# Another order of the first stage's work in the queues of five engines, with expert values fetched a step ahead

## The edit

Each line below names a place in an engine's queue; no operation is altered. SyncE asks for the expert values of batch b+1 at the start of step b, without the wait for the split before. GpSimd's loop has another order, and `residual` works on batch b-1 instead of b. TensorE, ScalarE and VectorE do several things some units later or earlier, and the copies of the normed x2 (`x2_high`, `x2_low`) move from unit 11 to unit 0 of the next step, so that the loops run one step longer.

```diff
 (SyncE)
             def load_values(b):
-                if b:
-                    sp.wait_ge(s["v_lo"], b)
                 sp.dma_start(t["v_full"][:, :, b * VCH:b * VCH + VCH], dr["vw"][:, :, b * VCH:b * VCH + VCH]).then_inc(s["vst_in"], 16)
             def step(b):
-                if has(b - 2):
-                    store_x2(b - 2)
+                if has(b + 1):
+                    load_values(b + 1)
                 if has(b + 3):
                     load_ctx(b + 3)
                     load_x(b + 3)
+                if has(b - 2):
+                    store_x2(b - 2)
+                if has(b + 2):
+                    stack_k(b + 2, 0)
                 if has(b):
                     maxima(b, 1)
                 if has(b + 2):
-                    stack_k(b + 2, 0)
-                if has(b):
-                    load_values(b)
+                    stack_k(b + 2, 1)
+                    stack_q(b + 2)
                 if b == B - 2:
...
-                if has(b + 2):
-                    stack_k(b + 2, 1)
-                    stack_q(b + 2)
+                if has(b - 1):
+                    store_x1(b - 1)
                 if has(b + 1):
                     maxima(b + 1, 0)
-                if has(b - 1):
-                    store_x1(b - 1)
                 if has(b):
                     load_residual(b)
...
-            for b in range(-2, B + 1):
+            for b in range(-2, B + 2):
                 step(b)
-            store_x2(B - 1)
 (GpSimd)
             for b in range(B + 1):
-                if has(b):
-                    v_split(b)
                 if has(b + 2):
                     q_low(b + 2)
                 if has(b - 1):
+                    residual(b - 1)
+                if has(b):
+                    v_split(b)
+                if has(b + 3):
+                    inverse_root(b + 3)
+                if has(b - 1):
                     inverse_root2(b - 1)
-                if has(b):
-                    residual(b)
                 if has(b + 3):
                     c_low(b + 3)
-                    inverse_root(b + 3)
 (ScalarE; its loop too runs to B + 2, as does VectorE's and TensorE's)
+                    if u == 0 and has(b - 2):
+                        x2_high(b - 2)
                     if u == 1 and has(b + 2):
+                        k_high(b + 2, 0)
                         x_copy(b + 2)
-                        k_high(b + 2, 0)
-                    if u == 3 and has(b + 2):
+                    if u == 4 and has(b + 2):
                         q_high(b + 2)
-                    if u == 3 and has(b):
+                    if u == 4 and has(b):
                         max_high(b, 1)
-                    if u == 8 and has(b + 1):
+                    if u == 9 and has(b + 1):
                         max_high(b + 1, 0)
-                    if u == 10 and has(b + 3):
+                    if u == 9 and has(b + 3):
                         c_high(b + 3)
-                    if u == 11 and has(b - 1):
-                        x2_high(b - 1)
 (VectorE)
+                    if u == 0 and has(b - 2):
+                        x2_low(b - 2)
-                    if u == 2 and has(b + 2):
+                    if u == 3 and has(b + 2):
                         q_scaled(b + 2)
-                    if u == 3 and has(b):
+                    if u == 4 and has(b - 1):
+                        attended(b - 1)
+                    if u == 4 and has(b):
                         max_low(b, 1)
                     if u == 4 and has(b + 2):
                         k_low(b + 2, 1)
-                    if u == 4 and has(b - 1):
-                        attended(b - 1)
-                    if u == 6 and has(b + 3):
+                    if u == 5 and has(b + 3):
                         stats(b + 3)
-                    if u == 8 and has(b + 1):
+                    if u == 9 and has(b + 2):
+                        values(b + 2, 1)
+                    if u == 9 and has(b + 1):
                         max_low(b + 1, 0)
-                    if u == 9 and has(b - 1):
+                    if u == 10 and has(b - 1):
                         x2_norm(b - 1)
-                    if u == 9 and has(b + 3):
+                    if u == 10 and has(b + 3):
                         norm(b + 3)
-                    if u == 10 and has(b + 2):
-                        values(b + 2, 1)
-                    if u == 11 and has(b - 1):
-                        x2_low(b - 1)
 (TensorE)
                     if u == 0 and has(b + 2):
                         k_project(b + 2, 0)
-                        x_transpose(b + 2)
-                    if u == 1 and has(b + 2):
-                        q_project(b + 2)
+                    if u == 1 and has(b + 2):
+                        x_transpose(b + 2)
-                    if u == 2 and has(b):
-                        max_transpose(b, 1)
+                    if u == 2 and has(b + 2):
+                        q_project(b + 2)
                     if u == 3 and has(b - 1):
                         weighted_transpose(b - 1)
+                    if u == 3 and has(b):
+                        max_transpose(b, 1)
-                    if u == 9 and has(b + 2):
+                    if u == 8 and has(b + 2):
                         v_project(b + 2, 2)
-                    if u == 10 and has(b - 1):
+                    if u == 11 and has(b - 1):
                         x2_transpose(b - 1)
```

## What the kernel has to compute

```python
def xcond(query, key, value, tau, delta, ...):          # 16 heads of 16
    q, k, v = heads(query @ Wq.T + bq), heads(key @ Wk.T + bk), heads(value @ Wv.T + bv)
    scores = (q @ k^T * tau + delta) / 4
    return (softmax(scores) @ v) @ Wo.T + bo
x = x + xcond(layernorm(x), ctx, ctx, tau, delta, ...)
x = x + ffn(layernorm(x), ...)      # 8 heads x 8 experts, weights v_w, o_w
```

## Baseline

| | before |
|---|---|
| time, median of 3 runs | 1578.16 us (1575.99 to 1587.44) |
| profiled execution: its time / its span | 1574.2 us / 1572.2 us |
| busy share of the span | PE 75%, DVE 58%, ACT 30%, POOL 12% |
| mean granted TensorE clock | 0.883 |
| transfers | 147.12 MB, mean 94 GB/s |

### One profiled run, no edit

The page is one execution under the profiler, slowest core; times in us unless marked ns, Lnnn a source line. Parts: engine busy times, 40 slices in busy tenths (PEclk is TensorE's granted clock), DMA queues, the critical chain, the costliest instruction groups (busy, mean ns, idle before and its releaser), DMA issues. The chain is left out here.

```text
span 1572.2 us, 24150 instructions
## 1 busy us (share of the span) xinstructions
PE 1186.1 (75%) x7888; PEld 992.1 (63%) x7888; DVE 915.7 (58%) x2148; ACT 473.0 (30%) x1139; POOL 194.5 (12%) x178
## 2 busy tenths in 40 slices
PE   3645544445544546589999999999996699999998
PEld 2534443444444445468787888878785578888887
DVE  4533333333333334376566666666664798888897
ACT  1222122222222223322332323323232444344343
POOL 4011111111111111140000000000001430000000
PEclk8877676777777778799999999999999699999999
DMA  5543333334433435301111010110103756666653
GB/s 115 87 70 70 61 70 65 68 69 74 73 73 73 73 61 123 114 31 38 30 34 32 19 36 19 31 44 19 36 20 125 281 195 221 208 225 223 228 181 130
DMA packets 148161, 147.12 MB, mean 94 GB/s; under 512 B 48364, under 2 KB 143232, under 8 KB 147072
## 3 DMA queue, kind: packets, MB, share of 16 engines
q1 hardware_dynamic: 148096, 146.27, 36.0%
HBM read 106.37 MB, written 15.65 MB: 78 GB/s over the span
## 5 line engine op out<-in xcount | busy, mean ns | idle before, releaser
L1358 PE MATMUL ps<-c_ow,c_wh 128*128 (+1 forms) x896 | 322.9, 403 | 35.6 <-DVE c_wl L1307 35.6
L1055 DVE SCALAR_TENSOR_TENSOR b_vacc<-ps,b_gate,b_vacc 112x128 f32<-112x128 f32 x896 | 246.4, 345 | 130.3 <-ACT b_vacc L956 82.6
L1359 PE MATMUL ps<-c_ow,c_wl 128*128 (+1 forms) x896 | 254.9, 284 | 0.0
L402 ACT ACTIVATE a_pf<-ps 125x448 f32<-125x448 f32 x192 | 103.8, 544 | 446.3 <-PE ps L684 446.1
L1358 PEld LDWEIGHTS ps<-c_ow,c_wh 128*128 128x128 f32 x896 | 171.9, 192 | 79.5 <-issue 37.2
L657 PE MATMUL ps<-a_kst,a_qst 114*112 114x376 f32 x256 | 80.6, 401 | 181.0 <-DVE a_nm L526 180.9
L1136 PE MATMUL ps<-v_hi,b_x2v 128*112 128x512 f32 x640 | 211.2, 399 | 0.0
L526 DVE TENSOR_REDUCE a_nm<-ps 112x2 f32<-112x750 f32 x128 | 120.1, 938 | 130.7 <-PE ps L657 130.2
L1289 ACT CAST c_wh<-ps 128x512 fp32r<-128x512 f32 x224 | 131.0, 587 | 196.7 <-DVE ps L1313 166.4
L1313 DVE TENSOR_TENSOR ps<-c_cx,c_gb 128x512 f32<-128x512 f32 x224 | 170.4, 784 | 19.3 <-DMA c_gb<-gscr 19.2
L1359 PEld LDWEIGHTS ps<-c_ow,c_wl 128*128 128x128 f32 x896 | 173.4, 194 | 0.0
(11 more groups left out here) (154 smaller groups left out, 1795.6 us busy)
## 6 DMA issues: line engine op xcount, KB each, us to landing
c_gb<-gscr SPq DMA_DIRECT2D x56, 1024.0 KB, 5.1
a_kst<-a_kh SPq DMA_DIRECT2D x64, 188.0 KB
cscr<-b_cs SPq DMA_DIRECT2D x32, 224.0 KB, 2.5
c_stage<-in_ow SPq DMA_DIRECT2D x7, 1024.0 KB, 9.0
c_cx<-cscr SPq DMA_DIRECT2D x7, 1024.0 KB, 5.8
a_cst<-in_ctxT SPq DMA_DIRECT2D x16, 376.0 KB, 3.5
a_kst<-a_kl SPq DMA_DIRECT2D x32, 188.0 KB
v_lo_full<-in_vw SPq DMA_DIRECT2D x16, 320.0 KB, 7.6
```

The source lines that it names most:

```text
L402: a.activation(pf[n % RING][:], PS[0:KC, 2 + n % 2, 0:4 * S], ACT.Exp).then_inc(s["p"], 1)
L1055: ins = v.scalar_tensor_tensor(out=vacc[:, h], in0=PS[0:S, u % 4, k * P:(k + 1) * P], scalar=gate[:, G * odd + h, e:e + 1], in1=vacc[:, h] ...
L1358: mm(PS[:, 4 + 2 * slot + i], wh[q][:, e, r], ow[:, he], start=(first and e == 0), stop=False, skip_group_check=True)
L1359: m = mm(PS[:, 4 + 2 * slot + i, 0:D], wl[q][:, e, r], ow[:, he, 0], start=False, stop=False, skip_group_check=True)
```

## Measured

| | before | after |
|---|---|---|
| time, median | 1582.23 us (4 runs, 1575.99 to 1587.44) | 1359.81 us (4 runs, 1359.2 to 1363.67) |
| profiled execution: its time / its span | 1574.2 / 1572.2 us | 1359.2 / 1357.3 us |
| busy share of the span: PE, DVE, ACT, POOL | 75, 58, 30, 12% | 86, 69, 35, 14% |
| mean granted TensorE clock | 0.883 | 0.941 |
| transfers | 147.12 MB, 94 GB/s | 147.12 MB, 108 GB/s |

The account below looks back on a forecast made before the run. It took two recurring waits for GpSimd to bound the first stage: 219 us gained over 13 steps, less 26 us given back, left 194 us, so 1578 - 194 = 1384 us, rounded to 1380 us for the clock, range 1345 to 1435.

Parts of the forecast that it names:

- Two waits for GpSimd bound the step: First stage: TensorE waits 5.29 us before the x2 transposes and 11.56 us before a scores product, of 40.2 us a step.
- All 16.9 us are on the path: First stage: removing both waits saves 16.9 us in each of 13 steps, 219 us; 23.3 us a step stay.
- A TensorE that rests less holds its higher clock longer: TensorE's clock: less rest should keep it higher, a gain counted only by rounding 1384 to 1380 us.
- 2 us a step given back: First stage: denser transfers and second-half row maxima late for unit 6 return 2 us a step, 26 us in 13.
- The strongest way to the other side: Transfer queue: maxima and stacked keys behind prefetched values cost TensorE 17 us again, 1600 us; slower by over 1%: chance 0.02.

## Looking back

### Why the prediction was right, and where its sum was not

The main cause of the measured outcome, 222 us less (ratio 0.8601): three places in two queues. GpSimd's loop no longer holds the two roots behind a late transfer, the expert values come a step ahead, and SyncE issues the first half of the stacked keys before the maxima. These three alone, with all units of the other engines as before, took 1360.55 us; the whole change took 1359.81.

- **Two waits for GpSimd bound the step, 16.9 of 40.2 us:** 5.3 us before the transposes of the normed x2 and 11.6 us before a scores product, each behind a root that GpSimd delivers late. Right as a reading of the profile: each went when its cause was taken away. With the values ahead alone the kernel took 1512.1 us and the wait of 5.3 us was gone; with GpSimd's loop alone it took 1434.94 us and the wait of 11.6 us was gone. (5.3 us was one step's wait; the mean was 4.7, 56.1 us in 12 steps.)
- **All 16.9 us are on the path, 13 steps, 219 us; 23.3 us a step stay.** This is the step that failed. With exactly these two causes removed the kernel took 1417.78 us, 159 us less and not 219, and a step took 28.4 us (340.8 / 12). A third wait lay hidden under the second: at the same place, unit 0 of the next step, TensorE needs the first half's row maxima, whose transfer sits behind sixteen others (stacked keys and queries and the second half's maxima). While GpSimd held TensorE there for 11.6 us, these landed unseen; without that, they cost 3.5 us a step (41.9 us in 12). The prediction subtracted idle times as if nothing else ended at the same moment.
- **The change as a whole nevertheless saved what the sum said**, because it also moves the first half of the keys ahead of the maxima. The prediction gave this move no gain of its own. Put back alone in the changed kernel, it cost 55 us (1415.2 us); added alone to the two removed waits, it gave 57 us (1360.55 us). That the 60 us too many in the sum and the 57 us left out of it nearly cancel is luck.
- **A TensorE that rests less holds its higher clock longer; rounded from 1384 to 1380 us.** Right in direction, too small, and not where it was expected. The two waits removed alone brought nothing: the products of twelve steps took 246.1 us busy, 243.5 in the kernel before, though the mean granted clock, which counts idle time too, rose from 0.75 to 0.84. With the keys' move they took 223.3 us at 0.94. So the hidden wait cost twice: TensorE stood still for 2.6 to 4.3 us, and then the same pair of products took 0.73 us at a granted clock of 0.50 instead of 0.45 us at 1.00.
- **2 us a step given back, 26 us,** because the second half's maxima, transposed a unit later, may arrive late. Mis-sized: the step takes 23.89 us, 0.6 us above the 23.3, so 8 us. The named wait is real, 2.1 us in each step. But the same moves take away a wait of 1.7 us a step for the scaled queries, which the kernel with unmoved units still has, and the products take 1.3 us less a step than before, mostly a return of the keys' move. That the moved units are a wash is shown by 1360.55 against 1359.81 us. These 18 us are most of the way from the forecast, 1380 us, to the measured time.
- **The strongest way to the other side: maxima and keys queue behind the prefetched values, 17 us a step.** The queue was the right place to look and the values the wrong transfer. The stacked keys and queries make the queue long, and at its worst here it cost some 4 us a step.

The transfers share one queue. In the kernel with both waits removed, the maxima needed 5.1 us from issue to the product they release; with the first keys sent earlier, 2.6 us. The Trainium skill, DMA: Bandwidth & Descriptors, "Queues, rings and completion order", says that each DMA engine consumes descriptors in ring order; the trace fits this: the transfer that took 5.1 us had sixteen ahead of it, issued in 10.1 us without a pause, and the DMA engines stayed busy for some 2.8 us after it was issued; the one that took 2.6 us had ten ahead of it, and the engines were nearly at rest when it was issued (a mean share of 0.24 in the 0.7 us behind).

Parts of this gain don't add up. The rest of the change without GpSimd's loop and the early values gained 125 us on its own (1452.19 us), these two without the rest 159 us, together 217 us. Both take away the wait before the x2 transposes, which can be gained only once. Not tried: GpSimd's loop with the keys' move and late values, so what the early fetch adds at the end is open; it added 17 us to GpSimd's loop (1434.94 to 1417.78 us) before the keys moved.

### What to carry to other kernels

An idle time that one engine causes is not yet a gain: ask what else must arrive at that same moment, and by when it would, before subtracting it. In a queue served in order, move early what is ready early: some seven microseconds of earlier issue for one group of transfers were worth 55 us over the stage, with no work removed. An operation that waits for a transfer should stand behind, not ahead of, short operations on which other engines wait: with the values still late, a short root behind their split cost TensorE 5.75 us a step. A wait can also cost more than its length, if TensorE's products run slower behind it: look at the busy time of the same products, and not at the idle time alone.

### What the hardware showed that was not expected

In the changed kernel some short operations of VectorE take about three times as long in the mean, with the same shapes. Groups on VectorE, 60 to 620 us, before and after (busy us, mean ns, idle before):

```profile
L517 DVE TENSOR_SCALAR a_x<-a_xb,a_mv,a_rstd 112x256 f32<-112x256 f32 x13 | 5.4, 412 | 60.6 <-POOL a_rstd L311 60.6
L531 DVE COPY a_nmd<-a_nm 112x16 f32<-112x16 f32 x28 | 4.9, 175 | 2.9
```

```profile
L529 DVE COPY a_nmd<-a_nm 112x16 f32<-112x16 f32 x30 | 17.6, 588 | 3.1
L515 DVE TENSOR_SCALAR a_x<-a_xb,a_mv,a_rstd 112x256 f32<-112x256 f32 x16 | 17.4, 1088 | 1.3 <-POOL a_rstd L308 1.3
```

```profile
295.13 1.78 POOL L277 TENSOR_TENSOR a_cl<-a_cst,a_ch 128x752 fp32r<-128x752 f32 x1 [1.17 <-ACT a_ch L351]
295.73 1.33 DVE L515 TENSOR_SCALAR a_x<-a_xb,a_mv,a_rstd 112x256 f32<-112x256 f32 x1
```

The last fence, from the timeline after, shows the pattern: the norm of x2 starts at 295.73 us inside GpSimd's `c_low` and ends at 297.06, just after `c_low` does (296.91). A copy of `a_nm` that starts inside the value split's subtraction (284.03 to 285.56) does the same: 1.07 us, to 285.59. The Trainium skill, SBUF — State Buffer, "SBUF: two separate sides", says that VectorE in a two-port mode and GpSimd take a shared port pair by an exclusive lock, and that the loser blocks fully; the trace agrees as far as it goes, with 1.33 us where the operation takes 0.41 alone, but it shows neither the port nor the mode. The reductions from PSUM, in the same queue, keep their 0.94 us. In the kernel with both waits removed, the keys early and all units unmoved, norm and copy keep their length (397 and 175 ns) and the time is the same, so this cost is at best balanced by what the moved units bring.
